# A cross-attention stack on one core: the MLP issued in two halves, among the groups of the two attentions

**Trace summary.** How to read it: one execution, slowest core, us unless ns; L and a number is a source line. 1 busy time by engine, 2 the same in 40 slices (tenths; PEclk the granted TensorE clock), 3 DMA queues, 4 the chain that set the end, 5 groups by cost and what they waited for, 6 DMA issues and landing times. The chain is left out here.

```text
span 2852.8 us, 33745 instructions
## 1 busy us (share of the span) xinstructions
PE 2642.6 (93%) x12488; PEld 2155.5 (76%) x12488; DVE 1467.8 (51%) x2035; ACT 802.0 (28%) x1115; POOL 729.1 (26%) x428
## 2 busy tenths in 40 slices
PE   7699999999699999999999999999996998989885
PEld 5587778777588888888888888888885776767673
DVE  7567777777443333223333233332232777778775
ACT  2333333333221111111111111111111444444543
POOL 1223232332001111001111001110012465566665
PEclk9899999999899999999999999999997999999997
DMA  6232122222321111011111011110115133344431
GB/s 222 89 97 84 63 96 92 96 65 65 118 77 61 63 63 63 15 48 62 62 62 44 27 54 62 62 62 16 48 49 192 52 116 102 114 132 132 132 100 44
DMA packets 171164, 228.52 MB, mean 80 GB/s; under 512 B 57953, under 2 KB 66401, under 8 KB 171106
## 3 DMA queue, kind: packets, MB, share of 16 engines
q1 hardware_dynamic: 171106, 227.73, 23.9%
HBM read 131.23 MB, written 96.47 MB: 80 GB/s over the span
## 5 line engine op out<-in xcount | busy, mean ns | idle before, releaser
L1273 DVE CAST mlp_g_hi<-mlp_g_full 128x512 fp32r<-128x512 f32 x256 | 186.3, 728 | 888.9 <-PE mlp_acc L1335 834.8
L1254 ACT ACTIVATE mlp_g_full<-mlp_hid,bias 128x512 f32<-128x512 f32 x256 | 176.7, 690 | 1139.2 <-PE mlp_hid L1325 1139.2
L1325 PE MATMUL mlp_hid<-mlp_x_hi,mlp_w_hi 128*128 128x512 f32 x1024 | 399.1, 390 | 15.6 <-DVE mlp_x_lo L1263 15.6
L534 POOL TENSOR_TENSOR at_probs<-at_probs,at_row_inv 128x1024 f32<-128x1024 f32 x128 | 243.9, 1905 | 650.8 <-DVE at_row_inv L779 437.1
L1325 PE MATMUL mlp_hid<-mlp_x_hi,mlp_w_lo 128*128 128x512 f32 x1024 | 398.8, 389 | 0.0
L1325 PE MATMUL mlp_hid<-mlp_x_lo,mlp_w_hi 128*128 128x512 f32 x1024 | 398.8, 389 | 0.0
L1335 PE MATMUL mlp_acc<-mlp_g_hi,mlp_w_hi 128*128 128x512 f32 x1024 | 398.3, 389 | 0.0
L1335 PE MATMUL mlp_acc<-mlp_g_lo,mlp_w_hi 128*128 128x512 f32 x1024 | 398.3, 389 | 0.0
L1335 PE MATMUL mlp_acc<-mlp_g_hi,mlp_w_lo 128*128 128x512 f32 x1024 | 398.3, 389 | 0.0
L1196 POOL TENSOR_TENSOR mlp_x_sum<-mlp_x 128x512 f32<-128x512 f32 x16 | 20.6, 1285 | 1218.8 <-DVE mlp_x L1304 1218.8
L1325 PEld LDWEIGHTS mlp_hid<-mlp_x_hi,mlp_w_hi 128*128 128x128 f32 x1024 | 192.6, 188 | 56.2 <-DVE mlp_x_lo L1263 16.1
(11 more groups left out here) (127 smaller groups left out, 4645.2 us busy)
## 6 DMA issues: line engine op xcount, KB each, us to landing
x_in<-in_xT SPq DMA_DIRECT2D x16, 1024.0 KB, 6.0
at_x_res<-in_xT SPq DMA_DIRECT2D x16, 1024.0 KB, 7.6
x_scratch<-at_x_res SPq DMA_DIRECT2D x16, 1024.0 KB, 4.5
mlp_x<-x_scratch SPq DMA_DIRECT2D x16, 1024.0 KB, 5.5
x_scratch<-mlp_x SPq DMA_DIRECT2D x16, 1024.0 KB, 4.2
x_hi_scratch<-mlp_x_hi SPq DMA_DIRECT2D x16, 1024.0 KB, 4.2
x_lo_scratch<-mlp_x_lo SPq DMA_DIRECT2D x16, 1024.0 KB, 4.2
at_x_hi<-x_hi_scratch SPq DMA_DIRECT2D x16, 1024.0 KB, 7.8
```

What stands on the lines that cost most here:

```text
L534: pool.tensor_tensor(p3, p3, row_inv[:, b % 2].unsqueeze(2).to_broadcast([P, HEADS, S]), ALU.mult).then_inc(probs_ready, 1)
L1254: act.activation(g_full[:, j % 2], hid[:, j % 4], ACT.Gelu_apprx_tanh, bias=b1[:, j:j + 1]).then_inc(gelu_made, 1)
L1273: dve.tensor_copy(g_hi[:, j % 2], g_full[:, j % 2]).then_inc(g_hi_made, 1)
L1325: mm = pe.matmul(hid[:, j % 4], w[:, j, c], xs[:, u, c], start=(n == 0), stop=(n == 3 * C - 1))
```

**Starting point.**

| what | before |
|---|---|
| time, median of 3 runs | 2858.93 us |
| the three runs, each whole | 2855.53, 2858.93, 2858.99 us |
| span of the profiled execution | 2852.8 us |
| TensorE matmul busy | 2642.6 us (93%), 12488 matmuls |
| VectorE busy | 1467.8 us (51%) |
| ScalarE busy | 802.0 us (28%) |
| GpSimd busy | 729.1 us (26%) |
| granted TensorE clock, mean | 0.971 |
| DRAM read, written | 131.23, 96.47 MB |

**Task.**

```python
# layer 0: cross-attention, 16 heads of 32, then an MLP
q, k, v = heads(x @ Wq + bq), heads(ctx @ Wk + bk), heads(ctx @ Wv + bv)
x = x + merge(softmax(q @ k.T / sqrt(32)) @ v) @ Wo + bo
x = x + gelu(x @ W1 + b1) @ W2 + b2                  # 512 -> 2048 -> 512
# layer 1: cross-attention with relu on Q, K and V, a key mask, a causal mask, a query mask
Q, K, V = (heads(relu(a @ W.T + b)) for a, W, b in ((x, Wq, bq), (ctx, Wk, bk), (ctx, Wv, bv)))
a = softmax(masked(Q @ K.T / sqrt(32))) * query_mask
y = merge(a @ V) + x
out = gamma * (y - mean(y)) / (std(y) + 1e-8) + beta
```

**Patch.** One function now builds both attentions and the MLP. The first attention's tile `a` is worked in one period together with the first half of the MLP (hidden chunks 0 to 7) of tile `a - 1`; the second attention's tile with the second half (chunks 8 to 15) of the tile after it. The half sum of the MLP goes through DRAM (`y`), as do the two parts of the MLP's input. Attention is worked in groups of 4 heads x 512 queries (scores of one group: 4 x 256 elements a row, one buffer), and the products with V follow each group. MLP and attention share PSUM: two banks for the MLP (hidden and output in turn), two accumulators, two banks of scores, two of transposes. The output of four hidden chunks is summed in PSUM, and VectorE adds it to the tile. In the second attention the key mask is added by a matmul 128 rows deep (one row of data, the others zero) instead of one row deep. GELU's high part moves from VectorE to ScalarE; several low parts move to GpSimd.

The order of TensorE's work in a period, and what it was:

```diff
-  score(t, 0), turn_probs(t-1, 3), score(t, 1), values(t, 0..3), turn_probs(t, 0), project(t, 0), project(t, 1), ...
-  # then, in a stage of its own: for j in range(J + LAG): first(t, j); then(t, j - LAG)
+            def body(second, a, m):
+                first(second, m, 0)
+                first(second, m, 1)
+                queries(second, a, 0)
+                first(second, m, 2)
+                queries(second, a, 1)
...
+                first(second, m, 3)
+                score(second, a, 0)
+                then(second, m, 0)
+                score(second, a, 1)
+                queries(second, a, 2)
+                then(second, m, 1)
+                turn(second, a, 0)
+                score(second, a, 2)
+                queries(second, a, 3)
+                then(second, m, 2)
+                turn(second, a, 1)
+                score(second, a, 3)
+                then(second, m, 3)
+                first(second, m, 4)
+                values(second, a, 0)
+                first(second, m, 5)
+                values(second, a, 1)
+                turn(second, a, 2)
+                first(second, m, 6)
+                turn(second, a, 3)
+                first(second, m, 7)
+                values(second, a, 2)
+                if not second:
+                    values(second, a, 3)
+                    then(second, m, 4)
+                    project(a, 0)
+                    project(a, 1)
+                    then(second, m, 5)
+                    project(a, 2)
+                    project(a, 3)
+                    then(second, m, 6)
+                    then(second, m, 7)
+                    return
+                then(second, m, 4)
+                values(second, a, 3)
+                then(second, m, 5)
+                turn_out(a, 0)
+                turn_out(a, 1)
+                then(second, m, 6)
+                turn_out(a, 2)
+                turn_out(a, 3)
+                then(second, m, 7)
```

`first` makes a hidden chunk (12 matmuls), `then` an output chunk from four hidden chunks (12 matmuls). Their waits, and those of the scores:

```diff
+            def first(second, m, j):
...
+                if j in (0, 1, 4, 5):
+                    wait(pe, y_made, n - 1)
+                else:
+                    pe.wait_ge(gelu_made, n - 1)
...
+            def then(second, m, g):
...
+                if c < 2:
+                    pe.wait_ge(gelu_made, n + 3)
+                else:
+                    pe.wait_ge(y_made, n - 1)
...
+            def score(second, a, c):
...
+                wait(pe, shifted, n)
...
+                        pe.matmul(scores[:, b:b + 2].rearrange("p b (h s) -> p (b h) s", s=S), ones_r[:],
+                                  neg_r[:].unsqueeze(1).to_broadcast([P, 2 * HC, S]), start=True, stop=False,
+                                  skip_group_check=True)
```

```diff
+    for g in (0, 1, 2):
+        body(0, tile_of(g), tile_of(g - 1) if g else None)
+    with eng.Fori(0, 6) as b:
...
+    body(0, tile_of(15), tile_of(14))
+    body(0, None, tile_of(15))
+    body(1, None, tile_of(16))
...
+    body(1, tile_of(30), tile_of(31))
+    body(1, tile_of(31), None)
```

More of the change, by code:

```diff
@@ L18 @@
 J = FF // P
+JH = J // 2
 B = 8
@@ L238, in _ @@
                 mm.then_inc(group_ready, 1)
[L241 to L260, removed]
+Tile = namedtuple("Tile", "n half u fixed")
@@ new lines, in next_keys, with store_out @@
+            def next_keys(second, a):
+                if a.u == 1 and not (a.fixed and a.n == 31):
+                    layer = 1 if second or (a.fixed and a.n == 15) else 0
+                    b = a.half + 1 - 8 * layer
+                    sp.wait_ge(s_ready, 4 * a.n + 4)
+                    load_k(layer, b)
+                    return layer, b
+                return None
+            def store_out(n):
+                sp.wait_ge(beta_made, 4 * (n - NT) + 4)
+                sp.dma_start(out_dram[n - NT], out_sb[:]).then_inc(out_stored, 16)
@@ new lines, in affine, with split_low @@
+            def affine(n, b):
+                count = 4 * (n - NT) + b + 1
+                pool.wait_ge(normed_made, count)
+                pool.tensor_tensor(out_sb[:, b], out_sb[:, b], gb[:, 0], ALU.mult).then_inc(gamma_made, 1)
+                pool.wait_ge(gamma_made, count)
+                pool.tensor_tensor(out_sb[:, b], out_sb[:, b], gb[:, 1], ALU.add).then_inc(beta_made, 1)
+            def split_low(hi, lo, raw, parts, made, done, first):
+                for i in range(parts):
+                    pool.wait_ge(made, first + i + 1)
+                    n = hi.shape[1] // parts
+                    rows = slice(i * n, (i + 1) * n)
+                    pool.tensor_tensor(lo[:, rows], raw[:, rows], hi[:, rows], ALU.subtract).then_inc(done, 1)
@@ new lines, in body @@
+            def body(second, a, m):
+                if not second:
+                    if a is not None:
+                        for c in range(C):
+                            normalise(a, c)
+                        if a.fixed and a.n == 0:
+                            split_low(w2[0][0], w2[0][1], w2_raw[0], 2, w2_hi_made, w2_lo_made, 0)
+                        for c in range(C):
+                            low_hidden_in(a, c)
+                        if not (a.fixed and a.n == NT - 1):
+                            split_x(a.n + 1)
+                    else:
+                        split_low(w2[1][0], w2[1][1], w2_raw[1], 2, w2_hi_made, w2_lo_made, 2)
+                    return
+                before = a is not None and not (a.fixed and a.n == NT)
+                if before:
+                    root(a.n - 1)
+                if a is not None:
+                    low_queries(a, 0)
+                    low_queries(a, 1)
+                if before:
+                    affine(a.n - 1, 0)
+                    affine(a.n - 1, 1)
+                if a is not None:
+                    normalise(a, 0)
+                    low_queries(a, 2)
+                    normalise(a, 1)
+                    low_queries(a, 3)
+                if before:
+                    affine(a.n - 1, 2)
+                if a is not None:
+                    normalise(a, 2)
+                if before:
+                    affine(a.n - 1, 3)
+                if a is not None:
+                    normalise(a, 3)
+                if m is not None:
+                    if m.fixed and m.n == NT:
+                        pool.wait_ge(gb_loaded, 16)
+                    for c in range(C):
+                        low_x2(m, c)
+                    sum_x2(m)
@@ L608, in queries, with split_x, split_high @@
-            def queries(t, m, u):
-                k = HEAD - 4 + m
-                act.wait_ge(acc_ready, head_through(t, k))
+            def split_x(n):
+                if not isinstance(n, int) or n >= 1:
+                    act.wait_ge(x_loaded, 16 * n)
+                    act.wait_ge(w_ready, 4 * n)
+                for c in range(C):
+                    act.activation(xo_hi[:, c], x_in[:, c], ACT.Copy).then_inc(x_hi_made, 1)
+            def split_high(hi, raw, parts, done):
+                for i in range(parts):
+                    n = hi.shape[1] // parts
+                    rows = slice(i * n, (i + 1) * n)
+                    act.activation(hi[:, rows], raw[:, rows], ACT.Copy).then_inc(done, 1)
@@ new lines, in exps, with high_probs @@
+            def exps(a, c):
+                if a is None:
+                    return
+                act.wait_ge(shifted, 4 * a.n + c + 1)
+                act.activation(probs[:, c % 2], probs[:, c % 2], ACT.Exp, scale=SCALE).then_inc(exp_made, 1)
+            def high_probs(a, c):
+                if a is None:
+                    return
+                wait(act, v_ready, 4 * a.n + c - 1)
+                for e in range(2):
+                    act.wait_ge(t_ready, 8 * a.n + 2 * c + e + 1)
+                    act.activation(pT_hi[:, c % 2, e], turned[:, e], ACT.Copy).then_inc(pT_hi_made, 1)
@@ new lines, in x2_high, with outputs @@
+            def x2_high(m, c):
+                if m is None:
+                    return
+                act.wait_ge(y_made, 8 * m.n + 4 + c + 1)
+                if c == 0 and not (m.fixed and m.n == NT):
+                    act.wait_ge(q_ready, 4 * m.n)
+                act.activation(xo_hi[:, c], x_res[:, m.u, c], ACT.Copy).then_inc(x2_hi_made, 1)
+            def outputs(a, b):
+                if a is None:
+                    return
+                n = a.n - NT
+                act.wait_ge(o_ready, 4 * n + b + 1)
+                if b == 0:
+                    wait(act, out_stored, 16 * n)
+                act.activation(out_sb[:, b], acc[:, b % 2], ACT.Copy).then_inc(out_copied, 1)
@@ new lines, in standardise, with body @@
+            def standardise(n, b):
+                act.wait_ge(ln_ready, n - NT + 1)
+                act.activation(out_sb[:, b], out_sb[:, b], ACT.Identity, bias=ln[:, 3, b:b + 1],
+                               scale=ln[:, 2, b:b + 1]).then_inc(normed_made, 1)
+            def body(second, a, m):
+                before = second and a is not None and not (a.fixed and a.n == NT)
```

(341 more changed lines are left out.)

1238 lines of the change are left out of this document (352 added, 886 removed).

**Estimate beforehand.** TensorE was taken to bound the kernel wherever work is queued; keys, joint periods, lone tiles and MLP halves, weight splitting and normalisation summed to 2744 us, with mask -13 and new waits +15 giving about 2745, range 2690 to 2820.

**After the run.** Faster: a run takes 6.7% less time than it did.

The changed kernel takes 2667.77 us (median of 4 runs, 2665.49 to 2671.80) against 2858.49 us before: a ratio of 0.9334, with a 95% interval of 0.9321 to 0.9347, or 191 us less. The forecast was 2745 us, 2690 to 2820.

What follows compares the result with a forecast made beforehand.

Steps and rivals of the forecast that it cites:

- the price of the mask: Key-mask matmul, second attention: 128 rows deep instead of one, half of 0.42 against 0.226 us back on 128, -13 us.
- the end: After the last matmuls: 30 us for the last normalisation, taken from the tail of the kernel before.
- weight splitting in the middle: Between the two joint stretches: 15 us for weight splitting, added to 87 us for two MLP halves alone.
- keys: Stretch ahead of the first attention tile: 95 us.
- tile 0's first attention alone: One of two attention tiles running alone; the two together 78 us plus some 50 exposed.
- 15 joint periods, first attention: First attention tile plus half an MLP tile per period: 15 x (37.8 + 43.5) = 1220 us.
- two MLP halves alone, weight splitting: One MLP half on each side of the middle runs alone: 87 us plus 15 for weight splitting.
- 15 joint periods, second attention: Second attention tile plus half an MLP tile per period: 15 x (34.4 + 43.5) = 1169 us, before the mask's -13.
- last tile alone and layer norm: Kernel's end: one of two lone attention tiles (together 78 plus some 50 us exposed), then 30 us for normalisation.
- new waits in the periods: Inside the joint periods: new waits, an estimate of +15 us.
- Matmul spacing and busy shares: TensorE: 0.226 us per MLP matmul; attention tiles of 200 and 180 matmuls take 39.9 and 38.3 us, 37.8 and 34.4 busy.
- The way to a slower kernel that it named: Single buffers chained through VectorE and ScalarE: 5 us stalls in 30 periods add 150, about 2880 us; slower given 0.12.

**Why the prediction was right about the side and wrong about the size.**

The main cause of the gain is the one that the forecast named: MLP work stands where TensorE paused in the attentions. With MLP and attention of each period issued one after the other instead, the same kernel took 3339.3 us against 2667.8, and TensorE waited for softmax and the low parts of queries again. In the changed kernel it is busy 1206 of 1213 us in the joint periods of the first attention. A second, smaller cause is the key mask, added by a matmul 128 rows deep instead of one: with that matmul back at one row the changed kernel took 2713.1 us, so 45 of the 191 us are the mask's, and about 145 belong to the new order and what goes with it.

The step that failed most is the price of the mask. The forecast allowed 13 us for it where 45 were measured; with 45 it would have stood at 2713 us, and a range as wide as the stated one around that would have held the measured 2668. The allowances for the end (20 us too much) and for weight splitting in the middle (13 us too much) went the same way.

Where those 145 us came from can be read from the traces, by differences, not from a run of its own. One tile of the first attention and an MLP half cost 39.9 + 43.5 us before and 80.9 jointly: 2.5 us x 15 = 38. For the second attention, at one mask row in both, it is 39.2 + 43.5 against 78.6: 4.1 x 15 = 62. The other 45 or so lie at the stage borders and the ends; 24 of them are the border before the second attention, where TensorE was busy 2 us. Not all of the 145 us was idle time: over the span TensorE's idle time fell by 88 us and its busy time by 98, and the mask explains only about half of the latter.

Point by point, the terms of the forecast's sum against the changed kernel's trace (the 50 us that it allowed for the two attention tiles alone are put at 25 each, and the mask's 13 at the periods of the second attention):

| term | forecast, us | measured, us |
|---|---|---|
| keys | 95 | 93 |
| tile 0's first attention alone | 39.9 + 25 = 65 | 63 |
| 15 joint periods, first attention | 1220 | 1213 |
| two MLP halves alone, weight splitting | 87 + 15 = 102 | 89 |
| 15 joint periods, second attention | 1169 - 13 = 1156 | 1136 |
| last tile alone and layer norm | 38.3 + 25 + 30 = 93 | 73 |
| new waits in the periods | 15 | within the periods |
| sum, from unrounded terms | 2745 | 2667 |

- **Matmul spacing and busy shares: right, with a slip in the count.** 0.226 us a matmul in the MLP, and a tile's busy time in the attentions, gave 81.3 us for a joint period of the first attention; it takes 80.9, with some 40 us of VectorE work in it, as forecast. For the second attention the forecast spread the trace's matmuls over tiles of 180, but the trace holds 184 a tile (the four row sums are eight in it). With 184 its rows give 39.2 us a tile, 35.2 of them busy, instead of 38.3 and 34.4: 12 us more over 15 periods. That this slip brought the forecast closer to the result was luck.
- **The mask: mechanism right, size wrong, the largest miss.** The forecast gave it 13 us, half of the difference between 0.42 and 0.226 us, 128 times, with no reason for the half. Two things failed. It counted the one-row matmul only and not its neighbours, which the same stretch of the trace before shows delayed: the mask starts 0.21 us behind the matmul ahead of it, and the matmul behind it takes 0.22 us to the next start, where 0.12 is usual between matmuls of this kind.

```profile
2625.44 0.28 PE L966 MATMUL at_scores<-at_k_hl,at_q_hi 128*128 128x256 f32 x1
2625.56 0.28 PE L967 MATMUL at_scores<-at_k_hl,at_q_lo 128*128 128x256 f32 x1
2625.77 0.50 PE L961 MATMUL at_scores<-at_neg_r,at_ones_r 1*128 1x512 f32 x1
2626.20 0.39 PE L965 MATMUL at_scores<-at_k_hl,at_q_hi 128*128 128x256 f32 x1
```

The one-row matmul costs 0.39 us in all, 128 times, or 50 us. And the half was not lost: in the old order, where the stage also waited for its softmax, the deeper mask alone brought 27 us; in a stage that the same change makes full on TensorE, 45 came back, 43 of them in the 15 joint periods. With that and with 184 matmuls a tile the second joint stretch comes to 1138 us forecast against 1136 measured.
- **The end: partly counted twice.** The 30 us for the last normalisation were taken from a 52 us window of the tail in which 20 us were still matmuls of the last tile, and a whole exposed tile stood in the sum beside it. The part behind the last matmul is 20 us in both kernels, which takes 10 off the 30; the last tile up to there took 53 us and not 63, of which the mask explains some 3. Together they take 73, not 93.
- **Weight splitting in the middle: no wait at all.** The 15 us were an allowance without a row. The splits of the second half's weights run on engines with time to spare there (VectorE is busy 29 of the 89 us, ScalarE 32, GpSimd 13), TensorE is busy 88.5 of them, and the two MLP halves take 89 us for 87 us of matmuls.
- **New waits: 30 us, paid for.** TensorE waits 9.6 and 20.6 us in the two joint stretches, yet these are 7 and 2 us below the forecast without waits, once the second has its 184 matmuls and the mask at its measured price. The matmuls themselves took less time than the old busy times said: 80.4 us busy in a joint period of the first attention, 81.3 forecast. Why is not shown; in the first attention it isn't the clock, which stood at 1.00 in the window that the forecast used. The way to a slower kernel that it named, stalls of 5 us a period on single buffers, asked for 150 us; 30 came, 1 us a period.

So the forecast lay 79 us above the traced span because its errors stood almost all on one side: mask 32 us too little, waits and pauses in the periods 24 too much, the end 18 (beside the mask), weight splitting 13, keys and first tile 4, and against them the 12 us of the matmuls not counted.

The clock may have a share in the gain that the forecast left out; no run prices it. After a pause the matmuls can run at 1.2 GHz. In the first tile of the changed kernel, which runs alone, eight transposes took 1.04 us ahead of a wait of 10.4 us and 1.94 us behind it, where the granted clock was 0.52 (133.8 to 137.6 us):

```profile
122.43 1.04 PE L1089 MATMUL turned<-ident,probs 128*128 128x128 f32 x8
133.87 1.94 PE L1089 MATMUL turned<-ident,probs 128*128 128x128 f32 x8 [10.41 <-DVE pT_lo L825]
```

The second attention before ran at a granted clock of 0.95 and the joint periods run at 1.00. From the mean clocks of the two whole runs, 0.971 and 0.986, and the two levels, an estimate is some 165 us at 1.2 GHz before and some 75 after, idle time included; the 90 us less are worth 45 us of matmul time at most. The section on the clock gate in the Trainium skill's "TensorE: Matmul & The Clock Gate" (Part 1) says that the gate is released by activity and closes after idling; the traces agree, 0.986 over the changed kernel, 0.971 before, 0.925 with the periods taken apart.

**What to carry to other kernels.**

Where one stage fills an engine without a pause (1394 of 1394 us here) and another leaves it waiting on a chain through other engines, issuing the first between the steps of the second can win back the second's idle time: over the span TensorE idled 210 us before and 122 after. Finer groups pay only with that work between them: the same groups cost 22 us a period more when nothing stood there. Price a saving on an engine by how full that engine is after the change, not before it: one and the same mask brought 27 us in the old order and 45 in the new. Price it with its neighbours too, from start to start. And give an allowance a row: a wait that is only feared belongs in the range, not in the middle.

**What the hardware showed that was not expected.**

A matmul one row deep was not a cheap one here, in a stream of 128-row matmuls. It holds TensorE for 0.43 us where the same 512 columns with 128 rows take 0.23 to 0.24, and it delays the matmul behind it (0.22 instead of 0.12 us to the next start) and holds back its own start behind the one ahead (0.21 instead of 0.12). Filling the other 127 rows with zeros removed all three. "TensorEngine Tiling (Array Packing)" in the Trainium skill, under Key Properties, says that a change of tiling mode drains TensorE; the delays on both sides would fit that, but no run here shows that the one-row matmul is such a change, and its own doubled time stays unexplained.
